# Attention scores from two float32r parts on halves of the rows, with the causal mask added in PSUM

## The edit

q and k are split into two float32r parts in place of three bf16 parts, so a head has four products of parts, 32 rows, and two shift rows. Heads 0 to 7 lie on rows 0 to 33 and heads 8 to 15 on rows 64 to 97, and the matmuls of a unit alternate between the sides. The mask is added to the scores by two matmuls with an identity ahead of the exponential, and VectorE's minimum is gone. The block maxima use the same parts, with all four products. Their tiles share memory with the second slot of q and k, which is loaded after the last block maxima.

```diff
-NPARTS = 3
+NPARTS = 2
 PROWS = NPARTS * D
 QROWS = NPARTS * PROWS
+SIDES = 2
+SIDE = P // SIDES
+HS = H // SIDES
 SROWS = QROWS + 2
...
-        qT = sb("qT", [P, 2, H, T], BF16)
-        kT = sb("kT", [P, 2, H, T], BF16)
+        qT = sb("qT", [P, 2, HS, T])
+        kT = sb("kT", [P, 2, HS, T])
+        mq = qT[:, 1, :, :].rearrange("p (n g) t -> p n g t", g=G)
+        mk = kT[:, 1, :, :].rearrange("p (n g) t -> p n g t", g=G)
...
-                def rest_of(n, m):
+                def second_part(n, m):
...
-                    dve.scalar_tensor_tensor(out=rem[:, m, :], in0=pq[:, pa_bank(n, m), :], scalar=bT[:, col:col + 1],
-                                             in1=parts[:, n % 2, m, 0, :], op0=ALU.add, op1=ALU.subtract).then_inc(s_r1, 1)
-
-                def last_part(n, m):
-
-                    dve.wait_ge(s_p2, 2 * n + m + 1)
-                    dve.tensor_tensor(parts[:, n % 2, m, 2, :], rem[:, m, :], parts[:, n % 2, m, 1, :],
-                                      ALU.subtract).then_inc(s_p3, 1)
+                    dve.scalar_tensor_tensor(out=parts[:, n % 2, m, 1, :].bitcast(F32R), in0=pq[:, pa_bank(n, m), :],
+                                             scalar=bT[:, col:col + 1], in1=parts[:, n % 2, m, 0, :],
+                                             op0=ALU.add, op1=ALU.subtract).then_inc(s_p2, 1)
...
-                def second_parts(n):
-                    for m in range(2):
-                        act.wait_ge(s_r1, 2 * n + m + 1)
-                        act.activation(parts[:, n % 2, m, 1, :], rem[:, m, :], ACT.Copy).then_inc(s_p2, 1)
...
-                        pe.matmul(pm[:, bank + b, at * P:(at + m) * P], mq[rows, n % 2, hg, qt * P:(qt + 1) * P],
-                                  mk[rows, n % 2, hg, kt * P:(kt + m) * P],
+                        pe.matmul(pm[:, bank + b, at * P:(at + m) * P], mq[rows, n % 2, hg, qt * P:(qt + 1) * P].bitcast(F32R),
+                                  mk[rows, n % 2, hg, kt * P:(kt + m) * P].bitcast(F32R),
...
-                def hide_masked(un, u):
...
-                    dve.tensor_tensor(v, v, m, ALU.min).then_inc(a_m, 1)
...
-                        h = 2 * G * (g // 2) + 2 * a + g % 2
+                        rows, h = slice(SIDE * (a // 2), SIDE * (a // 2) + SROWS), head(g // 2, a, g % 2) % HS
                         o = ps[:, s + c0 // 512, c0 % 512:c0 % 512 + nq]
-                        mm = pe.matmul(o, kT[0:SROWS, k % 2, h, kt * P:(kt + 1) * P], qT[0:SROWS, k % 2, h, 0:nq],
-                                       start=(c0 % 512 == 0), stop=True, skip_group_check=True)
+                        pe.matmul(o, kT[rows, k % 2, h, kt * P:(kt + 1) * P].bitcast(F32R),
+                                  qT[rows, k % 2, h, 0:nq].bitcast(F32R),
+                                  start=(c0 % 512 == 0), stop=False, skip_group_check=True)
+                    for b in range(2):
+                        blocks = ps[:, s + b, :].rearrange("p (n c) -> p n c", c=P)
+                        diagonal = blocks[:, 3:4, :] if u < 2 else blocks[:, 2:4, :] if u < 4 else blocks[:, 1:4:2, :]
+                        n = 1 if u < 2 else 2
+                        mm = pe.matmul(diagonal, ident_bf[:, :], hide_t[:, :].unsqueeze(1).to_broadcast([P, n, P]),
+                                       start=False, stop=True, skip_group_check=True)
                     mm.then_inc(a_s, 1)
...
-                    pe.wait_ge(a_m, gg * NU + us[-1] + 1)
+                    pe.wait_ge(a_e, gg * NU + us[-1] + 3)
```

More of the change, by code:

```diff
@@ L1 @@
-import struct
 from contextlib import ExitStack
@@ L12 @@
 I32 = mybir.dt.int32
+F32R = mybir.dt.float32r
 P = 128
@@ L28 @@
 ST = [(0, P), (P, P), (2 * P, CAP - 2 * P)]
-NPARTS = 3
+NPARTS = 2
 PROWS = NPARTS * D
 QROWS = NPARTS * PROWS
-QBLOCKS = 2 * NPARTS
-MLOADS = 16
+SIDES = 2
+SIDE = P // SIDES
+HS = H // SIDES
+MLOADS = 12
+LOADS = 9
 EPS = 1e-5
 FAR = 1.0e6
-HUGE = 3.0e38
 MASKED = -1.0e30
@@ L40 @@
 RING = 10
-BF16_ONES = struct.unpack("<f", bytes([0x80, 0x3F, 0x80, 0x3F]))[0]
 class Count:
@@ L60, in moe_attention_kernel @@
                          Wr, W1, b1, W2, b2, fw1, fb1, fw2, fb2, out):
-    qp_d = nc.dram_tensor("qp_d", (B * QBLOCKS * P, T), BF16, kind="Internal").ap()
-    kp_d = nc.dram_tensor("kp_d", (B * NPARTS * P, T), BF16, kind="Internal").ap()
+    qp_d = nc.dram_tensor("qp_d", (B * NPARTS * P, T), F32, kind="Internal").ap()
+    kp_d = nc.dram_tensor("kp_d", (B * NPARTS * P, T), F32, kind="Internal").ap()
     xnT_d = nc.dram_tensor("xnT_d", (P, TOK), F32, kind="Internal").ap()
     xg_d = nc.dram_tensor("xg_d", (SLOTS, P), F32, kind="Internal").ap()
-    sh_d = nc.dram_tensor("sh_d", (B + 2, P, P), BF16, kind="Internal").ap()
+    sh_d = nc.dram_tensor("sh_d", (B, P, P), F32, kind="Internal").ap()
     y_d = nc.dram_tensor("y_d", (SLOTS, P), F32, kind="Internal").ap()
@@ L91, in moe_attention_kernel @@
         ident = sb("ident", [P, P])
-        keep_min = sb("keep_min", [P, P])
+        hide_t = sb("hide_t", [P, P], BF16)
+        ident_bf = sb("ident_bf", [P, P], BF16)
         BC = [("b2", E * P), ("fb2", P), ("bv", P), ("bo", P)]
@@ L104, in moe_attention_kernel @@
         wgt = sb("wgt", [P, TOPK + 1, NT])
-        qT = sb("qT", [P, 2, H, T], BF16)
-        kT = sb("kT", [P, 2, H, T], BF16)
+        qT = sb("qT", [P, 2, HS, T])
+        kT = sb("kT", [P, 2, HS, T])
+        mq = qT[:, 1, :, :].rearrange("p (n g) t -> p n g t", g=G)
+        mk = kT[:, 1, :, :].rearrange("p (n g) t -> p n g t", g=G)
         xT2 = sb("xT2", [P, 2, T])
         c12 = ctx.enter_context(ExitStack())
-        mq = sb("mq", [P, 2, G, T], BF16, c=c12)
-        mk = sb("mk", [P, 2, G, T], BF16, c=c12)
         xn_all = sb("xn_all", [P, NT, P], c=c12)
@@ L120, in moe_attention_kernel @@
         hide = sb("hide", [P, P], BF16, c=c12)
-        ident_bf = sb("ident_bf", [P, P], BF16, c=c12)
         route = sb("route", [P, 3, NT * E], c=c12)
@@ L148, in moe_attention_kernel @@
         mhalf = sb("mhalf", [P, NT], c=c1)
[L149 to L152, removed]
+        parts = sb("parts", [P, 2, 2, NPARTS, T], c=c1)
+        wn = parts[:, 1, 1, 0, :].rearrange("p (w c) -> p w c", w=4)
+        brows_dh = parts[0:NBR, 1, 1, 1, 0:P]
         pt = banks("pt", 1, c1)
@@ L160, in moe_attention_kernel @@
         p_rank = pl[:, 0, 512 - NT:512]
-        zeros = qT[:, 0, :, :].rearrange("p h t -> p (h t)").bitcast(F32)[:, 0:SLOTS // 2]
+        zeros = qT[:, 0, :, :].rearrange("p h t -> p (h t)")[:, 0:SLOTS // 2]
         s_x = [sem(f"x_loaded{i}") for i in range(5)]
@@ L189, in moe_attention_kernel @@
         s_p1 = sem("part1_ready")
-        s_r1 = sem("rem_ready")
         s_p2 = sem("part2_ready")
-        s_p3 = sem("part3_ready")
         s_xst = sem("xnT_stored")
@@ L224, in bc8, with load_rows, some @@
             return a.unsqueeze(2).to_broadcast([P, NT, E])
-        def load_qk(sp, nb, slot, sem):
[L228 to L234, removed]
+        def load_rows(sp, q_rows, k_rows, nb, heads, sem):
+            def some(d, first, n):
+                rows = d[bass.ds(nb * NPARTS * P + first * H, n * H), :].rearrange("(r h) t -> r h t", h=H)
+                return rows[:, heads, :].rearrange("r h t -> r (h t)")
+            sp.dma_start(q_rows(0, QROWS), some(qp_d, 0, PROWS).unsqueeze(0)
+                         .to_broadcast([NPARTS, PROWS, (heads.stop - heads.start) * T])).then_inc(sem, 16)
+            for a in range(NPARTS):
+                sp.dma_start(k_rows(a * PROWS, PROWS), some(kp_d, a * D, D).unsqueeze(0)
+                             .to_broadcast([NPARTS, D, (heads.stop - heads.start) * T])).then_inc(sem, 16)
@@ L236, in load_m, with rows_of @@
+        def load_qk(sp, nb, slot, sem):
+            for side in range(SIDES):
+                def rows_of(tile):
+                    return lambda r, n: tile[SIDE * side + r:SIDE * side + r + n, slot, :, :].rearrange("r h t -> r (h t)")
+                load_rows(sp, rows_of(qT), rows_of(kT), nb, slice(HS * side, HS * (side + 1)), sem)
         def load_m(sp, n):
             for hq in range(G):
[L239 to L248, removed]
@@ L250, in load_shifts, with rows_of @@
+                def rows_of(tile):
+                    return lambda r, some: tile[QROWS * hq + r:QROWS * hq + r + some, n % 2, :, :].rearrange("r g t -> r (g t)")
+                load_rows(sp, rows_of(mq), rows_of(mk), n, slice(G * hq, G * (hq + 1)), b_ld[n % 2])
         def load_shifts(sp, n, k):
-            sp.dma_start(qT[QROWS:SROWS, k, :, :],
-                         sh_d.rearrange("b (a r) t -> (b a) (r t)", a=2)[bass.ds(2 * n, 2), :]
-                         .rearrange("a (h t) -> a h t", h=H)).then_inc(a_ld[k], 16)
+            for side in range(SIDES):
+                sp.dma_start(qT[SIDE * side + QROWS:SIDE * side + SROWS, k, :, :].rearrange("a h t -> a (h t)"),
+                             sh_d.rearrange("b (a s r) t -> (b a) s (r t)", a=2, s=SIDES)[bass.ds(2 * n, 2), side, :]).then_inc(a_ld[k], 16)
```

(173 more changed lines are left out.)

## What the kernel has to compute

```python
xn = _layernorm(x, axis=-1)
q = (xn @ Wq.T + bq).reshape(B, T, H, D)          # B, T, H, D = 8, 512, 16, 8
k = (xn @ Wk.T + bk).reshape(B, T, H, D)
v = (xn @ Wv.T + bv).reshape(B, T, H, D)
scores = jnp.einsum('bqhd,bkhd->bhqk', q, k) * attn_scale[0]
scores = jnp.where(mask[None, None], -jnp.inf, scores)   # causal: key after query is hidden
attn = jax.nn.softmax(scores, axis=-1)
out = jnp.einsum('bhqk,bkhd->bqhd', attn, v).reshape(B, T, C)
x = x + (out @ Wo.T + bo) + ffn(xn)               # ffn: 8 experts, top 2, capacity 320
```

## Baseline

| what | value |
|---|---|
| median of 3 runs | 507.67 us |
| the profiled execution, its span | 500.97 us, 499.1 us |
| TensorE matmul busy | 425.9 us (85%) |
| VectorE busy | 354.9 us (71%) |
| ScalarE busy | 340.2 us (68%) |
| GpSimd busy | 246.3 us (49%) |
| mean granted clock of TensorE | 0.928 of full speed |

### Profiler output for the unedited kernel

The page is one execution under the profiler, slowest core; times in us unless marked ns, Lnnn a source line. Parts: engine busy times, 40 slices in busy tenths (PEclk is TensorE's granted clock), DMA queues, the critical chain, the costliest instruction groups (busy, mean ns, idle before and its releaser), DMA issues. The chain is left out here.

```text
span 499.1 us, 10164 instructions
## 1 busy us (share of the span) xinstructions
PE 425.9 (85%) x3350; PEld 223.4 (45%) x3350; DVE 354.9 (71%) x772; ACT 340.2 (68%) x406; POOL 246.3 (49%) x252
## 2 busy tenths in 40 slices
PE   2989598879797916799999939999999999999994
PEld 1566545344352503455565523444443434444442
DVE  5674875578797943978888845778777777677775
ACT  2465543767686723488887828887878887888780
POOL 6477000677777788800000037716547465665671
PEclk9989798988897965899999968999999999999998
DMA  6868467432488792225342001372747474756001
GB/s 189 307 217 263 113 201 246 122 96 77 73 164 146 148 154 51 70 77 148 114 113 78 16 22 37 78 165 46 170 107 153 100 153 95 147 111 128 24 2 42
DMA packets 45615, 59.41 MB, mean 119 GB/s; under 512 B 9530, under 2 KB 37644, under 8 KB 44412
## 3 DMA queue, kind: packets, MB, share of 16 engines
q1 hardware_dynamic: 40332, 56.08, 46.1%
q0 software_dynamic: 4096, 2.62, 2.6%
q10 hardware_dynamic: 1152, 0.26, 0.3%
HBM read 44.00 MB, written 20.71 MB: 130 GB/s over the span
## 5 line engine op out<-in xcount | busy, mean ns | idle before, releaser
L1425 ACT ACTIVATE pb<-ps 128x1024 f32<-128x1024 f32 x160 | 155.4, 1024 | 30.3 <-PE ps L1547 30.3
L1460 DVE TENSOR_TENSOR pb<-pb,keep_min 128x512 f32<-128x512 f32 (+1 forms) x160 | 105.3, 669 | 58.9 <-ACT pb L1425 58.4
L1091 ACT ACTIVATE cp<-pm 128x1024 bf16<-128x1024 f32 x112 | 110.9, 1022 | 45.1 <-PE pm L1153 39.6
L1547 PE MATMUL ps<-qT,kT 74*128 74x384 bf16 (+3 forms) x512 | 96.0, 308 | 3.7 <-ACTq L1415 2.1
L924 POOL DMA_INDIRECT xg_d<-xn_all,idx x64 | 65.8, 1028 | 60.4 <-issue 60.4
L958 DVE TENSOR_REDUCE blkmax<-pm 128x8 f32<-128x1024 f32 x48 | 58.7, 1222 | 44.9 <-PE pm L1153 44.6
L1565 PE MATMUL po<-pb,v_s 128*32 128x512 f32 (+3 forms) x1024 | 89.3, 445 | 0.7 <-DVE pb L1460 0.7
L1391 POOL DMA_INDIRECT g<-y_d,idx_s x64 | 70.5, 1102 | 23.9 <-issue 17.1
L1547 PEld LDWEIGHTS ps<-qT,kT 74*128 74x128 bf16 x512 | 37.8, 98 | 76.7 <-ACT pb L1425 47.5
L1144 PE MATMUL pm<-mk,mq 32*128 32x128 bf16 (+3 forms) x512 | 43.5, 315 | 19.3 <-DMA mk<-kp_d 9.1
L1153 PE MATMUL pm<-hide,ident_bf 128*128 128x256 bf16 (+1 forms) x320 | 48.5, 265 | 0.0
(11 more groups left out here) (142 smaller groups left out, 570.3 us busy)
## 6 DMA issues: line engine op xcount, KB each, us to landing
qT<-qp_d SPq DMA_DIRECT2D x24, 384.0 KB
kT<-kp_d SPq DMA_DIRECT2D x24, 384.0 KB
mq<-qp_d SPq DMA_DIRECT2D x64, 64.0 KB, 3.1
mk<-kp_d SPq DMA_DIRECT2D x64, 64.0 KB, 3.2
w_s<-in_L_ffn_W_dram SPq DMA_DIRECT2D x16, 256.0 KB, 3.2
qp_d<-parts SPq DMA_DIRECT2D x8, 384.0 KB, 2.8
kp_d<-parts SPq DMA_DIRECT2D x8, 384.0 KB, 3.4
xT<-xnT_d SPq DMA_DIRECT2D x12, 256.0 KB, 4.7
```

Of the source, the lines that this page charges most:

```text
L1091: act.activation(cp[:, y % NCP, :, :], pm[:, bank:bank + 2, :].rearrange("p a (b c) -> p (a b) c", c=P), ACT.Copy).then_inc(b_cp, 1)
L1425: act.activation(pb[:, r, :], ps[:, s:s + 2, :].rearrange("p a c -> p (a c)"), ACT.Exp).then_inc(a_e, 1)
L1460: dve.tensor_tensor(v, v, m, ALU.min).then_inc(a_m, 1)
L1547: mm = pe.matmul(o, kT[0:SROWS, k % 2, h, kt * P:(kt + 1) * P], qT[0:SROWS, k % 2, h, 0:nq], start=(c0 % 512 == 0), stop=True, skip_group_ ...
```

## Expected

The prediction took TensorE to set the pace in the attention stage. It summed 3 us gained there, 7 us back in the first stage and 2 us lost in the block maxima to -8 us, about 499 us, range 476 to 529.

## Timing with the edit

Change in run time: +71.9%.

The changed kernel takes 868.69 us (median of 4 runs, 867.99 to 872.76) against 507.84 us (now four runs of the kernel before), a ratio of 1.719 with a 95% interval of [1.703, 1.735]. The experiments are compared with seven runs of the kernel before, whose median is 506.83 us. A run more than 1.5% above the fastest of its kernel counts as slow and is left out of the ratios. The profiled execution took 867.99 us with a span of 865.9 us. TensorE's matmuls are busy for 516.1 us of it (60%, before 425.9), VectorE 244.3 (28%, before 354.9), ScalarE 338.1 (39%), GpSimd 238.3 (28%); the mean granted clock of TensorE fell from 0.928 to 0.748.

A forecast was written before the change was run, and what follows sets the result against it.

The forecast's parts named there:

- 2 us lost in the block maxima: Block-maxima stage: loads of q and k double in bytes while the columns stay the same, costing 2 us.
- the attention was to gain 3 us: Attention: 0.2 us gained per group less added switches; between 8 us gained and 5 lost over 32 groups, 3 gained taken.
- from 2.1 to 1.1 us: Attention scores, per five-unit group: 2.1 us falls to 1.1 if halves run at once and float32r costs one cycle a column.
- The forecast's own way to the other side: Attention: float32r at two cycles or no overlap keeps scores at 2.1 us, masks add 0.85; about 527 us; slower by over 2%: 0.27.
- its other terms: Outside the attention: 7 us back in the first stage and 2 us lost in the block maxima.
- 0.85 us a group by columns alone: Attention masks on TensorE: 2048 full-array columns in ten more matmuls with weight loads, 0.85 us a group.
- VectorE's minimum lay off the path: Attention: VectorE's mask minimum, 105 us in all, lies beside the path; removing it gives almost nothing by itself.
- Seven microseconds were to come back from the shorter split: First stage: ScalarE's second and VectorE's third parts go, shortening their waits of 8.4 and 6.6 us; 7 us back.

## Afterwards

### Why the prediction was wrong

The forecast was 499 us, with a range to 529; the kernel took 868.69. The main cause is the form of the loads, which the forecast did not look at: with their dimensions in another order, at the same bytes and number of transfers, the kernel took 560.2 us, 308 less.

**The loads.** This is the step that failed: the forecast priced the loads of q and k by their bytes, as 2 us lost in the block maxima, and put the attention's loads at nothing without a reason. Against these 2 us stand 308, of which 212 lie ahead of the attention (its first score matmul came at 525.9 us and then at 313.7) and 95 in it and behind (340.0 and then 244.9). Bytes were the wrong measure. Each new load reads its rows twice, with the 2 copies as the source's first dimension, and it kept no more than two DMA engines' worth busy: in 45 us of the block maxima that held almost no compute, the DMA moved 53 GB/s at a share of 0.13, which is 2 of 16. A sequence of the attention loads about 2.4 MB, by estimate some 45 us at that rate, against some 30 us of work (244.9 us for eight sequences once the loads were mended). With the first dimension made 16 or 8, the DMA moved 184 GB/s at a share of 0.79 while a sequence was loaded. With the reverse edit in the kernel before, 24 rows read as 2 times 12, that kernel went from 507 to 697.8 us in one run. The Trainium skill, "DMA: Bandwidth & Descriptors", section "Why a DMA increments its semaphore by 16 and not by 1", says that a DMA uses the largest number of engines up to 16 that divides the sizes of the slowest dimension of both its source and its destination. The trace agrees, with a share of 0.13 where the first dimension is 2.

**How it spread.** All these loads, the stores of the parts, the expert rows and the next input are issued by one engine into one queue. In the changed kernel the split waited 83.8 us for stores, the block maxima 140.3 us for k, the experts 42.6 us for their rows, the attention's scores 57.9 us for the input that is loaded last. Of the 367 us between the profiled spans, 231 lie ahead of the attention. The low clock adds to it: the mean granted clock from 500 to 600, 600 to 700 and 700 to 800 us is 0.76 each time, against 1.00 from 350 to 550 us once the loads were mended (there too it stood at 0.50 from 310 to 350 us). The timeline of the changed kernel (start, us, what) shows the same eight matmuls of the product with v in an unbroken stretch and after a wait for a load:

```profile
724.77 1.07 PE L1560 MATMUL po<-pb,v_s 128*32 128x512 f32 x8
```

```profile
738.90 0.79 PE L1535 MATMUL ps<-qT,kT 34*128 34x512 f32 x2 [7.24 <-DMA xT<-xnT_d]
...
739.95 1.93 PE L1560 MATMUL po<-pb,v_s 128*32 128x512 f32 x8
```

After 7.24 us without work they took 1.93 us at a granted clock of 0.50, in place of 1.07 us at 1.00. How much of the 308 us is clock and how much waiting was not separated.

**The two halves.** A second step failed beside the loads: the attention was to gain 3 us, and even with the loads mended it took 244.9 us in place of 204.3. The forecast took the scores of a group (five units of four heads) from 2.1 to 1.1 us, if the halves run at once and float32r costs one cycle a column. The measured group fell from 2.51 to 2.17 us: two matmuls on different halves start together, but the pair of 512 columns takes 0.43 us, the time of 1024 columns at one a cycle. The forecast's own way to the other side, scores that stay at 2.1 us with masks on top, had this right. It priced it at 527 us; with its other terms, 507.67 + 27 - 7 + 2, the sum is 530.

**The masks.** They were put at 0.85 us a group by columns alone, and stand in the chain with 1.42. Without them, with the loads mended, the kernel took 514.14 us in place of 560.2, so they cost 46 us: about 36 at full clock, where a group took 6.93 us with them and 5.81 without, and about 10 because the half clock at the start of the attention lasted to 350 us with them and to 330 without. That VectorE's minimum lay off the path fits the traces, though its removal was not run by itself: TensorE waited 0.7 us for it before, and without minimum and masks a group took 5.81 us against 5.98, less of a gain than the 0.34 us that the scores gave. Its replacement stands on the engine that sets the pace.

**The first stage.** Seven microseconds were to come back from the shorter split. With the loads mended, the first block-maxima matmul starts at 92.8 us, against 88.8 before, so 4 us are lost; ScalarE waits 30.3 us there for stores of earlier parts. Until the attention starts, 18.9 us are lost in all. One part is the wait for the experts' rows, 18.0 us against 5.7 before. Whether the doubled bytes of q and k are behind this was not tried.

The sum from 507 to 869 us is then 308 us for the loads' form and 46 for the masks; 7 are left (514.14 against 506.83). In the profiled executions the run without masks starts its scores 16.4 us later than the kernel before (311.2 against 294.8) and spends 4.8 us less from there to the end (199.5 against 204.3); these 11.6 us are more than 7 because the profiled execution of the kernel before, 500.97 us, was one of its fastest.

### What to carry to other kernels

Read a load's first dimension, in the source and in the destination, before its bytes: here the copy that repeats rows was 308 us cheaper with the rows first and the repeats second. The mark of it was a low and flat DMA share (0.13) at a constant rate (53 GB/s) beside idle engines, and loads behind it in the queue paid as well. Work moved from an engine with slack to the one that sets the pace costs time there: the masks cost 46 us on TensorE, which had waited 0.7 us for them when VectorE did them.

### What the runs showed that was not expected

- Float32r matmuls on two halves of the rows start together, yet two of 512 columns take 0.43 us, no less than 1024 columns at one a cycle need. On one half they take 0.67 us, and two bf16 ones of 74 rows 0.54. Float32r weight loads are longer, 194 to 217 ns on average over the runs against 98 ns for bf16. That alternating sides hides them, and that this is the whole of the difference, is a reading of the trace and was not run by itself. What limits the pair was not tried.
- The price of one slow load was paid by loads that were not changed: in the kernel before with only the attention's loads turned, a load of the block maxima stood 69.8 us, against 9.1.
- The attention began at half clock, and for how long differed: in the kernel before it stood at 0.50 from 294 to 304 us, with the loads mended until 350 us, without the masks until 330, and with neighbouring scores on one side still from 350 to 400 us. In those 50 us that kernel issued 239 matmuls, and later, in 50 us at 1.00, 409. What sets the length was not tried.
